# A graph layer with routed experts on one core: a register load moved ahead of a transpose, x added on GpSimd, last_blocks written as one loop, expert weights issued in two earlier places, experts adding into the output

## The chip, the cores and the metric

The kernel runs on one core of a Trainium2 chip. The metric is device time in microseconds. Three runs before the change took 2386.42, 2386.46 and 2386.47 us; their median is 2386.46 us. In the text PE is TensorE, DVE is VectorE, ACT is ScalarE, POOL is GpSimd and SP is SyncE, which here only issues DMAs.

## The reference, cut to what matters

x has 3125 nodes of 256 features, and there are 50,000 edges, sorted by their target node dst. Two transformer convolutions of four heads of 64 features follow each other, then a mixture of eight experts of which each node takes two.

```
def _tconv(x, src, dst, edge_attr, ...):
    q, k, v = x @ Wq + bq, x @ Wk + bk, x @ Wv + bv      # by head
    e = edge_attr @ We
    kj, vj = k[src] + e, v[src] + e
    logits = einsum('ehc,ehc->eh', q[dst], kj) / sqrt(C)
    a = softmax of logits over the edges of one dst      # segment max, exp, segment sum
    return segment_sum(vj * a, dst) + x @ Ws + bs        # x @ Ws + bs is "skip" below
x = x + tconv2(relu(tconv1(layernorm(x))))
z = layernorm(x)
x = x + sum over the top 2 experts of (gelu(z @ W1 + b1) @ W2 + b2)
```

## The kernel before, in words

The kernel runs in stages, each a block that all engines enter and leave together: setup_and_first (indices, the first layer norm and products), edge_pass 1, chain_pass 1, node_blocks "middle", edge_pass 2, chain_pass 2, last_blocks, route, experts. Nodes are held as 25 blocks of 128 rows.

**edge_pass** walks over 392 tiles of 128 edges, cut into 440 slots. Ten slots make a half, worked in five pairs, and a pass has 44 halves; half u of a buffer has parity par. Each engine has its own list of work, written out by hand in stage(u, ...), and semaphores tie the lists together. SP issues for the next half e_si (the source rows), e_drow twice and e_ft ten times (the edge features, each after the load of a tile number into a register), and then five stores of partial sums. POOL gathers the rows of k and v. PE makes e (L846), the rows of q (L859, L862), the sums (L874), and once per half turns the logits (L882) and the maxima (L890). Ahead of each rows-of-q product PE loads a window number into a register (window_of). For four of the five pairs the products of e are queued ahead of this load; for the first pair of a half the load stands behind turn_logits. DVE adds e to the gathered rows (L982), multiplies with q (L993), reduces (L1000), scans the maxima, and builds e_hotT from e_drow (L1039). ACT weighs and copies.

**chain_pass** joins the partial sums of nodes whose edges lie in several tiles. POOL gathers four sets of rows (L1105), and PE, DVE and ACT work on them; SP loads buffers for the stage that follows (L1094) ahead of that, and at its end stores out (L1097). In pass 2 the buffers are skip and x, which DVE adds at the end (L1169).

**node_blocks "middle"** makes from each block the second layer's k, v, q and skip. POOL copies a block's two row numbers (L529) and gathers its two partial rows (L533) into part, a buffer of two blocks; for block j it first waits until DVE has scaled block j-2. DVE's list is blocks_on(j): begin(j) takes the maximum of the two partials (L559 mx, L561 dm), back(j-3) adds the bias to the products of block j-3 (L592, outs, also two buffers), finish(j) scales, joins and adds skip. PE turns the block and makes the products (L658), and SP stores outs as soon as it is there (L508, L511).

**last_blocks** has a first sweep over 13 pairs of blocks: POOL gathers four rows (L1265), DVE joins them into x1 (L1280 to L1302) and takes the moments (L1306, L1309). SP waits for each pair and issues one expert's four weight DMAs, and stores x1 to acc. After the last pair Sqrt is taken once for all, and a second sweep over 25 blocks normalises on DVE (L1331), turns on PE (L1372), copies on ACT (L1362) and scores (L1380, L1336). SP stores z.

**route** sorts nodes by expert, mostly on DVE. **experts** has 57 tiles: POOL gathers z (L1568), PE, DVE and ACT compute, and POOL adds y into acc_table by an indirect DMA (L1577), each waiting for the one before it. At the end SP copies acc_table to out (L1696).

Of the kernel before, what the change touches and what calls it, by code (L numbers as in the profile page):

```python
# [20 lines left out]
P = 128  # L21
N, D, H, C = 3125, 256, 4, 64
NB = -(-N // P)
# [23 lines left out]
HUGE = 3e38  # L47
LOW = -1e30
# [35 lines left out]
def kernel_program(nc, a):  # L84
    with ExitStack() as ctx:
# [6 lines left out]
        tables.update(z=dram("z_table", (NP + P, D)), acc=dram("acc_table", (NP + P, D)))  # L92
# [15 lines left out]
        with ExitStack() as ahead:  # L108

            early = lambda name, shape: ahead.enter_context(nc.sbuf_tensor(name, shape, F32))  # L110
            k.update(skip=early("skip1", [P, NB, D]), w2nd=early("w2nd", [P, 2, 4 * D]),
# [3 lines left out]
                                             (k["bias2nd"], a["bias2"][None, :].to_broadcast([P, 4 * D]))))  # L115
# [3 lines left out]
        k.update(x1=keep("x1", [P, NB, D]), skip=keep("skip2", [P, NB, D]))  # L119
        chain_pass(nc, a, tables, k, 2, ((k["skip"], blocks(tables["skip"])), (k["x1"], blocks(a["x"]))),  # L120
                   add=(k["x1"], k["skip"]))
        k.update(w1=keep("w1", [P, XN, 2, XH]), w2=keep("w2", [P, XN, HC, D]), b1=keep("b1", [P, XN, XH]),
                 b2=keep("b2", [P, XN, D]), scores=keep("scores", [P, NB, XN]),
                 perm=keep("perm", [P, TX], U32), expert=keep("expert", [1, TX], I32))
        last_blocks(nc, a, tables, k)
        route(nc, k)
        experts(nc, a, tables, k)
# [321 lines left out]
def node_blocks(nc, a, tables, k, kind, beside=None):  # L449
# [4 lines left out]
    with ExitStack() as ctx:  # L454
# [9 lines left out]
        if gather:  # L464
# [6 lines left out]
            s_part = [sem(f"part{i}") for i in range(2)]  # L471
        if norm:
# [22 lines left out]
        def _(sp):  # L495
# [24 lines left out]
        def _(pool):  # L520
# [163 lines left out]
def edge_pass(nc, a, tables, k, layer):  # L684
# [5 lines left out]
    with ExitStack() as ctx:  # L690
# [144 lines left out]
        def _(te):  # L835
# [14 lines left out]
            def queries(u, par, p):  # L850

                pair = u * PAIRS + p
                window = window_of(te, u, 0, p)
# [38 lines left out]
            def stage(u, par, half2, has_a, has_c):  # L892
                if isinstance(u, int) and u == 0:
                    for p in range(2):
                        features(0, 0, 0, p)
                    queries(0, 0, 0)
                if has_c:
                    turn_maxima(u)
                for p in range(PAIRS):
# [171 lines left out]
def chain_pass(nc, a, tables, k, layer, ahead, add=None):  # L1071
# [3 lines left out]
    with ExitStack() as ctx:  # L1075
# [657 lines left out]
```

## Time and profile before

| | us |
|---|---|
| median of three runs | 2386.46 |
| profiled execution | 2384.22 |
| its span, first to last instruction | 2382.1 |
| edge_pass 1, edge_pass 2 | 776.0, 777.4 |
| node_blocks "middle" | 130.2 |
| last_blocks | 135.1 |
| route | 34.4 |
| experts, without the last copy | 290.0 |
| the last copy | 12.8 |

| engine | busy us (share of the span) |
|---|---|
| PE | 1963.8 (82%) |
| DVE | 1674.9 (70%) |
| ACT | 1362.0 (57%) |
| POOL | 1220.3 (51%) |

A stage's time is the stretch between its first instruction and that of the next stage. Busy time is the union of an engine's instructions. "Issue" as the end of an idle time means that the engine waited for nothing that the profile shows. Work that overlaps is counted on each engine, so busy times do not add up to the span.

### The profile page before, as it was taken

The page shows a single profiled execution, that of the slowest core. Times are in us where ns is not written, and L with a number is a line of the kernel's source. Part 1 is how long each engine was busy: PE and PEld are TensorE (multiplying, and loading weights), DVE is VectorE, ACT ScalarE, POOL GpSimd, SP SyncE. Part 2 cuts the span into 40 slices and gives each one's busy share as a digit, 9 for nine tenths or more (in the row PEclk, how much of TensorE's full clock was granted, in tenths as well). Part 3 has the DMA queues.
Part 4 walks back from the last instruction along what each step waited for, and adds up shares of the span by engine and source line. Part 5 has one row for each costly group of instructions (what it writes and reads, how often), then busy time and mean ns, then how long its engine had stood idle before and what let it go on. Part 6 is the DMA issues. An engine that isn't in the chain of part 4 may idle for free. (4 is left out here: it accounts for less than half of the span.)

```text
span 2382.1 us, 52883 instructions
## 1 busy us (share of the span) xinstructions
PE 1963.8 (82%) x9157; PEld 1203.4 (51%) x9158; DVE 1674.9 (70%) x2842; ACT 1362.0 (57%) x4886; POOL 1220.3 (51%) x1259
## 2 busy tenths in 40 slices
PE   5959999999999995687999999999999501499994
PEld 2435555555555553334555555555555301466663
DVE  7848888888888883685888888888888456622221
ACT  1318787888787884122887888787888401121110
POOL 4345565656565561453655556565665053045553
PEclk9979999999999996798999999999999555599997
DMA  5578888888888884466888888888888476123333
GB/s 160 160 177 252 254 253 253 250 258 251 252 255 253 249 257 132 120 174 206 255 248 250 252 254 252 252 254 246 256 251 255 147 204 191 39 50 57 55 55 85
DMA packets 346598, 480.96 MB, mean 202 GB/s; under 512 B 65992, under 2 KB 279697, under 8 KB 346484
## 3 DMA queue, kind: packets, MB, share of 16 engines
q0 software_dynamic: 87648, 238.07, 37.7%
q1 hardware_dynamic: 258900, 242.35, 32.9%
q8 instruction: 16, 0.26, 0.0%
q14 instruction: 34, 0.28, 0.0%
HBM read 402.70 MB, written 97.79 MB: 210 GB/s over the span
## 5 line engine op out<-in xcount | busy, mean ns | idle before, releaser
L827 POOL DMA_INDIRECT e_work<-kv_table,e_si x880 | 895.5, 1018 | 647.4 <-PE e_ps_s L874 422.0
L846 PE MATMUL e_ps_e<-e_we,e_ft 112*128 112x256 f32 x3520 | 885.4, 395 | 42.0 <-DMA e_ft<-in_ft 40.7
L925 ACT ACTIVATE e_work<-e_work 128x64 f32<-128x64 f32 x3520 | 888.4, 335 | 11.4
L846 PEld LDWEIGHTS e_ps_e<-e_we,e_ft 112*128 112x128 f32 x3520 | 638.3, 191 | 257.1 <-issue 174.0
L982 DVE TENSOR_TENSOR e_work<-e_work,e_ps_e 128x1024 f32<-128x1024 f32 x440 | 535.2, 1216 | 33.4 <-PE e_ps_e L846 16.7
L993 DVE TENSOR_TENSOR e_prod<-e_work,e_ps_q 128x512 f32<-128x512 f32 x440 | 301.8, 686 | 166.7 <-issue 117.8
L859 PE MATMUL e_ps_q<-q,e_hotT 64*128 x880 | 306.1, 428 | 71.5 <-issue 70.2
L943 ACT COPY e_q_odd<-q 64x256 f32 x440 | 176.9, 402 | 244.3 <-issue 185.7
L874 PE MATMUL e_ps_s<-e_work,e_seg 128*64 128x264 f32 x1760 | 298.9, 419 | 12.1 <-issue 12.1
L862 PE MATMUL e_ps_q<-e_q_odd,e_hotT 64*128 64x256 f32 x880 | 306.6, 428 | 0.0
L1000 DVE TENSOR_REDUCE e_lg<-e_prod 128x8 f32<-128x512 f32 x440 | 299.9, 682 | 3.0
L859 PEld LDWEIGHTS e_ps_q<-q,e_hotT 64*128 64x128 f32 x880 | 129.8, 185 | 221.6 <-issue 221.6
L935 ACT COPY e_res<-e_ps_s 128x264 f32<-128x264 f32 x440 | 159.7, 363 | 76.0 <-PE e_ps_s L874 75.7
L874 PEld LDWEIGHTS e_ps_s<-e_work,e_seg 128*64 128x64 f32 x1760 | 88.4, 136 | 161.8 <-issue 153.9
L1663 ACT ACTIVATE x_hid<-x_ps_t 128x512 f32<-128x512 f32 x57 | 34.0, 597 | 215.0 <-PE x_ps_t L1623 211.7
L1577 POOL DMA_INDIRECT acc_table<-x_y,x_rows x57 | 90.4, 1585 | 103.9 <-DMA acc_table<-x_y,x_rows 86.2
L1686 DVE TENSOR_TENSOR x_pre<-x_ps_h,b 128x512 f32<-128x512 f32 x57 | 39.4, 692 | 146.0 <-PE x_ps_h L1613 146.0
L862 PEld LDWEIGHTS e_ps_q<-e_q_odd,e_hotT 64*128 64x128 f32 x880 | 129.8, 185 | 0.0
L1613 PE MATMUL x_ps_h<-w,x_zT 128*128 x228 | 114.2, 625 | 16.2 <-ACT x_zT L1657 10.4
L1633 PE MATMUL x_ps_y<-w,x_hid 128*128 x456 | 107.8, 379 | 0.8 <-ACT x_hid L1663 0.8
L1633 PEld LDWEIGHTS x_ps_y<-w,x_hid 128*128 128x128 f32 x456 | 86.7, 190 | 37.0 <-issue 28.1
L1372 PE MATMUL l_turn<-ident,l_z 128*128 128x128 f32 x25 | 11.4, 455 | 107.8 <-DVE l_z L1331 107.8
(260 smaller groups left out, 1677.3 us busy)
## 6 DMA issues: line engine op xcount, KB each, us to landing
e_ft<-in_ft SPq DMA_DIRECT2D x880, 112.0 KB, 3.5
partials<-e_res SPq DMA_DIRECT2D x440, 132.0 KB
e_drow<-local_dst SPq DMA_DIRECT2D x176, 80.0 KB
e_work<-kv_table,e_si POOLq DMA_INDIRECT x880
kv_table<-first_outs SPq DMA_DIRECT2D x25, 256.0 KB
skip<-skip_table SPq DMA_DIRECT2D x2, 3200.0 KB, 15.0
kv_table<-middle_outs SPq DMA_DIRECT2D x25, 256.0 KB
w<-in_w1x SPq DMA_DIRECT2D x8, 512.0 KB
```

Source lines behind the costliest of these rows:

```text
L827: nc.gpsimd.indirect_dma_start(work[:, par, i, p, KAT:SLOT], None, tables["kv"], bass.IndirectOffsetOnAxis(si[:, par, g:g + 1], 0), bounds ...
L846: mm = nc.tensor.matmul(ps_e[:, pair_slot(par, p), i], ft[:, par, i, p, c], we[:, c], start=(c == 0), stop=(c == 1))
L859: nc.tensor.matmul(ps_q[:, 0, 0:D], hotT[half_rows(0), par, p], k["q"][half_rows(0), ds(window, 1)].rearrange("p o d -> p (o d)"), start=T ...
L862: mm = nc.tensor.matmul(ps_q[:, 1, 0:D], hotT[half_rows(1), par, p], q_odd[half_rows(1), p], start=True, stop=True)
L874: mm = nc.tensor.matmul(ps_s[i * WIN:(i + 1) * WIN, pair_slot(par, p), 0:ROW], seg[:, par, i * PAIRS + p], work[:, par, i, p, 0:ROW], star ...
L925: mul = nc.scalar.activation(row[:, h * HW:h * HW + C], row[:, VAT + h * C:VAT + (h + 1) * C], ACT.Copy, scale=row[:, h * HW + C:(h + 1) * ...
L935: nc.scalar.copy(res[:, par, p], ps_s[:, pair_slot(par, p), 0:ROW]).then_inc(s_res, 1)
L943: nc.scalar.copy(q_odd[half_rows(1), p], k["q"][half_rows(1), ds(window, 1)].rearrange("p o d -> p (o d)")).then_inc(s_odd, 1)
L982: nc.vector.tensor_tensor(rows, rows, ps_e[:, pair_slot(par, p), :, None, :].to_broadcast([P, 2, 2, D]), ALU.add).then_inc(s_ee, 1)
L993: nc.vector.tensor_tensor(prod[:, pair_slot(par, p)], work[:, par, :, p, KAT:VAT], ps_q[:, :, 0:D], ALU.mult).then_inc(s_prod, 1)
L1000: nc.vector.tensor_reduce(own, prod[:, pair_slot(par, p)].rearrange("p t (h c) -> p t h c", h=H), AX.X, ALU.add).then_inc(s_lg, 1)
L1633: mm = nc.tensor.matmul(ps_y[:, s, 0:D], hid[:, s, c * P:(c + 1) * P], k["w2"][:, ds(e, 1), c].rearrange("p o d -> p (o d)"), start=(c == ...
```

## The change

It has six parts.

- edge_pass: the window number for the first pair of the next half is loaded into PE's register ahead of turn_logits.
- chain_pass: the loads for the next stage wait for the gathers; the store of out is issued from ACT's queue. Pass 1 loads x too. Pass 2 loads only skip (as x1) and then issues the first ten of 16 big expert weights, without waiting for them. The addition of x and skip is gone.
- middle: POOL adds x to the skip part of outs, three blocks behind its gathers, and SP's stores wait for that. So the skip table holds x + skip.
- last_blocks: one loop over pairs. POOL gathers three pairs ahead by the row numbers where they lie. ACT scales the first partial and normalises, DVE scales and adds the second. The deviations come in five batches of pairs. x1 goes to out instead of acc.
- route: SP issues the other six big weights and all 16 bias buffers.
- experts: PE and DVE wait for the weights at the start; the additions go to out, with rows past the end left out by a bounds check; the last copy is gone.

```diff
@@ chain_pass, called for pass 1 and pass 2
             chain_pass(nc, a, tables, k, 1, ((k["skip"], blocks(tables["skip"])), ...
-                                             (k["bias2nd"], a["bias2"][None, :].to_broadcast([P, 4 * D]))))
+                                             (k["bias2nd"], a["bias2"][None, :].to_broadcast([P, 4 * D])),
+                                             (k["x_in"], blocks(a["x"]))))
...
-        chain_pass(nc, a, tables, k, 2, ((k["skip"], blocks(tables["skip"])), (k["x1"], blocks(a["x"]))),
-                   add=(k["x1"], k["skip"]))
+        weights = expert_weights(a, k)
+        chain_pass(nc, a, tables, k, 2, ((k["x1"], blocks(tables["skip"])),), then=(weights[0:2 * WEIGHTS_EARLY], s_wx))
...
+            sp.wait_ge(s_in, 16 * CH)
             for buffer, source in ahead:
                 sp.dma_start(buffer[:], source).then_inc(s_ahead, 16)
-            sp.wait_ge(s_out, CH)
-            sp.wait_ge(s_m, 1)
-            sp.dma_start(tables["part"][NULL + 1:NULL + 1 + T]..., out[:]).then_inc(s_st, 16)
+            if then:
+                for buffer, source in then[0]:
+                    sp.dma_start(buffer, source).then_inc(then[1], 16)
@@ middle: SP's store, POOL
                 sp.wait_ge(s_out, j + 1)
+                if gather:
+                    sp.wait_ge(s_skip, j + 1)
...
+            def add_x(j, s):
+                wait_alone(pool, s_out, j + 1, s_ppassed)
+                own = outs[:, s, 3 * D:4 * D]
+                nc.gpsimd.tensor_tensor(own, own, block_of(k["x_in"], j), ALU.add).then_inc(s_skip, 1)
+
             def step(j, s, use):
                 if gather:
                     part_rows(j, s)
+                    if later(j, 3):
+                        add_x(j - 3, 1 - s)
...
-            each(pool, step)
+            each(pool, step, peel=2)
+            if gather:
+                for j in range(NB - 3, NB):
+                    add_x(j, j % 2)
@@ edge_pass, PE
                     if has_a and p + 1 < PAIRS:
-                        queries(u, par, p + 1)
+                        queries(u, par, p + 1, window_of(te, u, 0, p + 1))
+                    elif has_a and not is_last(u):
+                        window = window_of(te, u + 1, 0, 0)
+                        turn_logits(u, par)
+                        queries(u + 1, 1 - par, 0, window)
                     elif has_a:
                         turn_logits(u, par)
-                        if not is_last(u):
-                            queries(u + 1, 1 - par, 0)
@@ last_blocks, new lists of DVE, ACT and PE (bodies cut)
+    RP, RZ = 3, 6
+    BATCH = ((0, 3), (3, 6), (6, 9), (9, 11), (11, 13))
+    NORMED = ((),) * 4 + ((0,), (1,), (2,), (3,), (4,), (5,), (6, 7), (8,), (9, 10), (11, 12))
+            for p in range(NPAIR):                       # POOL
+                if p >= RP:
+                    pool.wait_ge(s_join, p - RP + 1)
+                ...                                      # four gathers into part[:, p % RP]
+            spread(0)                                    # DVE
+            for p in range(NPAIR):
+                if p + 1 < NPAIR:
+                    spread(p + 1)
+                join(p)                                  # waits s_first; 8 scalar_tensor_tensor of 65 columns
+                ...                                      # factors of the batch that ends here (reciprocal)
+                moments(p)
+                ...                                      # variances of the batch that ends with p
+                if p >= 2:
+                    for o in NORMED[p - 2]:
+                        score(o)
+            for p in range(NPAIR + 1):                   # ACT
+                if p >= 1:
+                    for o in NORMED[p - 1][-1:]:
+                        turned(o)                        # waits for PE's transposes of o
+                if p < NPAIR:
+                    first_scaled(p)                      # Exp, then 8 copies of 65 columns by a scale
+                ...                                      # deviations (Sqrt) of the batch that ends with p - 1
+                for o in NORMED[p]:
+                    normed(o)
+                    if o != NORMED[p][0]:
+                        turned(o - 1)
+            turned(NPAIR - 1)
+            turn(0)                                      # PE
+            for p in range(NPAIR):
+                if p + 1 < NPAIR:
+                    turn(p + 1)
+                products(p)
@@ route, SP; experts
+            for buffer, source in weights:
+                sp.dma_start(buffer, source).then_inc(s_wx, 16)
...
-                nc.gpsimd.indirect_dma_start(tables["acc"], bass.IndirectOffsetOnAxis(rows[:, s:s + 1], 0),
-                                             y[:, s % RING], None, compute_op=ALU.add).then_inc(s_add, 16)
+                nc.gpsimd.indirect_dma_start(a["out"], bass.IndirectOffsetOnAxis(rows[:, s:s + 1], 0),
+                                             y[:, s % RING], None, bounds_check=N - 1, oob_is_err=False,
+                                             compute_op=ALU.add).then_inc(s_add, 16)
...
+            te.wait_ge(s_wx, 16 * 4 * XN)
+            v.wait_ge(s_wx, 16 * 4 * XN)
             sp.wait_ge(s_add, 16 * TX)
-            sp.dma_start(a["out"], tables["acc"][0:N]).then_inc(s_out, 16)
-            sp.wait_ge(s_out, 16)
```

## Rows read from the trace of the kernel before

**Rows 1.** Stretches: from:to, length, busy us of PE, PEld, DVE, ACT, POOL, clock, DMA.

```profile
145.00:921.00 776.00, 718.81 (x3608) 440.93 (x3608) 636.51 (x924) 609.59 (x2245) 447.17 (x440) 0.98 0.84 247
...
961.40:1091.60 130.20, 98.95 (x250) 41.57 (x250) 95.55 (x225) 32.07 (x100) 56.63 (x75) 0.93 0.53 153
...
1909.80:2044.90 135.10, 30.51 (x150) 29.77 (x150) 78.58 (x219) 13.62 (x40) 56.78 (x65) 0.50 0.63 186
2044.90:2079.30 34.40, 6.81 (x54) 5.80 (x54) 28.31 (x50) 0.00 (x0) 1.00 (x9) 0.50 0.00 0
...
2369.30:2382.10 12.80, 0.00 (x0) 0.00 (x0) 0.00 (x0) 0.00 (x0) 0.00 (x0) 0.50 0.75 250
```

**Rows 2.** Waits of the whole run: who waited for whom, us, times, longest.

```profile
PE e_ps_q L859 <- issue: 70.2, 86, 1.4
...
DVE e_hotT L1039 <- DMA e_drow<-local_dst: 44.1, 36, 13.6
```

**Rows 3.** Timeline of SP's queue, both edge passes: start, length, instruction.

```profile
292.55 0.56 SPq L765 DMA_DIRECT2D e_si<-src_col  x1
...
873.00 0.56 SPq L765 DMA_DIRECT2D e_si<-src_col  x1
...
1703.40 0.56 SPq L765 DMA_DIRECT2D e_si<-src_col  x1
...
1823.71 0.56 SPq L765 DMA_DIRECT2D e_si<-src_col  x1
```

**Rows 4.** Waits of SP's queue, first from 145 to 300, then 1200 to 1836.

```profile
SPq L783 <- ACT e_res L935: 1.6, 2, 1.2
...
SPq L783 <- ACT e_res L935: 0.7, 1, 0.7
```

**Rows 5.** Timeline of DVE, the end of pass 1 and a half of pass 2.

```profile
887.49 1.21 DVE L982 TENSOR_TENSOR e_work<-e_work,e_ps_e 128x1024 f32<-128x1024 f32 x1
...
1715.67 1.21 DVE L982 TENSOR_TENSOR e_work<-e_work,e_ps_e 128x1024 f32<-128x1024 f32 x1
```

**Rows 6.** Timeline of the middle blocks, DVE and POOL; idle time and its end bracketed.

```profile
965.76 0.98 POOL L533 DMA_INDIRECT middle_part<-partials,middle_idx  x1 [0.81 <-POOL middle_idx L529]
967.04 0.95 POOL L533 DMA_INDIRECT middle_part<-partials,middle_idx  x1 [0.30 <-issue]
...
970.82 0.16 DVE L559 TENSOR_TENSOR middle_mx<-middle_part 128x4 f32<-128x4 f32 x1 [0.17 <-DMA middle_part<-partials,middle_idx]
...
980.16 1.22 DVE L592 TENSOR_TENSOR middle_outs<-middle_out,bias2nd 128x1024 f32<-128x1024 f32 x1 [0.81 <-PE middle_out L658]
...
983.70 0.15 DVE L559 TENSOR_TENSOR middle_mx<-middle_part 128x4 f32<-128x4 f32 x1
983.98 1.22 DVE L592 TENSOR_TENSOR middle_outs<-middle_out,bias2nd 128x1024 f32<-128x1024 f32 x1
...
1018.50 0.33 POOL L529 COPY middle_idx<-rows 128x2 uint32 x1 [1.27 <-DVE middle_scaled L570]
...
1075.22 0.16 DVE L559 TENSOR_TENSOR middle_mx<-middle_part 128x4 f32<-128x4 f32 x1 [0.20 <-DMA middle_part<-partials,middle_idx]
```

**Rows 7.** Groups by line: POOL's memset and its affine select of 1568 columns.

```profile
L1255 POOL MEMSET l_zero<- 128x256 f32 x1 | 0.3, 312 | 33.4 <-POOLq L1075 33.4
...
L235 POOL TENSOR_SCALAR_AFFINE_SELECT chain_mask<-chain_mask 98x1568 f32<-98x1568 f32 x1 | 1.5, 1514 | 0.1
```

**Rows 8.** Chain pass 1: timeline of POOL; DMA issues (count, size, us to landing).

```profile
926.69 0.97 POOL L1105 DMA_INDIRECT c_last<-partials,chain_rows  x1 [0.31 <-issue]
...
skip<-skip_table SPq DMA_DIRECT2D x2, 3200.0 KB, 15.0
```

**Rows 9.** ACT: eight scaled copies in a timeline; a table load by line.

```profile
1704.10 2.02 ACT L925 ACTIVATE e_work<-e_work 128x64 f32<-128x64 f32 x8
...
L1356 ACT ACT_TABLE_LOAD x1 | 1.3, 1283 | 0.0
```

**Rows 10.** DMA issues: the last copy (count, size, us to landing).

```profile
out<-acc_table SPq DMA_DIRECT2D x1, 3125.0 KB, 12.4
```

More of the change, by code:

```diff
@@ L1219, in _, with batch_of, batch_with @@
+        def batch_of(b):
+            return slice(2 * BATCH[b][0], min(2 * BATCH[b][1], NB))
+        def batch_with(p):
+            return [first <= p < end for first, end in BATCH].index(True)
         @block.sync
@@ L1270, in _ @@
         @block.vector
         def _(v):
[L1272 to L1282 removed]
+            c = Chain(v, s_vec)
@@ new lines, in spread @@
+            def spread(p):
+                w, s, ring = width(p), p % 2, p % RP
+                landed = sum(2 * width(o) for o in range(ring, p + 1, RP))
+                v.wait_ge(s_part[ring], 16 * landed)
+                if p >= 2:
+                    v.wait_ge(s_dm, p - 1)
+                c.after(nc.vector.tensor_tensor(mx[:, s, 0:w], part[:, ring, 0:w, 0, MAXAT:ROW],
+                                                part[:, ring, 0:w, 1, MAXAT:ROW], ALU.max))
+                if p >= 2:
+                    v.wait_ge(s_sc, p - 1)
+                nc.vector.tensor_tensor(dm[:, s, 0:w], part[:, ring, 0:w, :, MAXAT:ROW],
@@ L1301, in step @@
                 rows = pair_of(x1, p)
-                c.after(nc.vector.tensor_tensor(rows, joined[:, 0:w], rows, ALU.add), alone=True)
-                if not (isinstance(p, int) and p == NPAIR - 1):
-                    spread(p + 1, 1 - s, use + s)
-                for i in range(w):
-                    ins = nc.vector.bn_stats(stats[:, i], block_of(x1, p * 2 + i))
-                c.after(ins, alone=True)
-                for i in range(w):
-                    ins = nc.vector.bn_aggr(mv[:, i], stats[:, i])
@@ L1339, in sweep, with moments @@
-            def sweep(j, s, use):
-                norm(j, s, use)
-                if later(j):
-                    score(j - 2, s % 2)
-            each(v, sweep, NB, RING)
-            score(NB - 2, 1)
-            score(NB - 1, 0)
-            v.wait_ge(s_score, NB)
+                nc.vector.tensor_tensor(rows, joined[:, 0:w], rows, ALU.add).then_inc(s_x1, 1)
+            def moments(p):
+                v.wait_ge(s_x1, p + 1)
+                for i in range(width(p)):
+                    ins = nc.vector.bn_stats(stats[:, i], x1[:, 2 * p + i])
+                c.after(ins)
+                for i in range(width(p)):
+                    ins = nc.vector.bn_aggr(mv[:, 2 * p + i], stats[:, i])
+                ins.then_inc(s_mv, 1)
@@ L1355, in _ @@
-            act.wait_ge(s_var, 1)
-            nc.scalar.activation(rs[:], var[:], ACT.Sqrt).then_inc(s_std, 1)
-            def step(j, s, use):
-                act.wait_ge(s_turn, j + 1)
-                if later(j):
-                    act.wait_ge(s_mm, j - 1)
-                nc.scalar.copy(zT[:, s], ps_turn[:, s, 0:D].rearrange("p (c n) -> p c n", c=2)).then_inc(s_zT, 1)
-            each(act, step)
+                act.wait_ge(s_sc, p + 1)
+                for i in range(w):
+                    for h in range(H):
+                        ins = nc.scalar.activation(scaled[:, s, i, h], part[:, ring, i, 0, head(h)], ACT.Copy,
+                                                   scale=sc[:, s, i, 0, h:h + 1])
@@ L1389, in _, with route @@
-            each(te, step, NB, RING)
-            products(NB - 1, 0)
-def route(nc, k):
+            turn(0)
+            for p in range(NPAIR):
+                if p + 1 < NPAIR:
+                    turn(p + 1)
+                products(p)
+def route(nc, k, weights, s_wx):
     with ExitStack() as ctx:
```

287 lines of the change are left out of this document (150 added, 137 removed).

## The prediction

> **What bounds the kernel now.** I read the table by stage first [rows 1]. One core runs its stages one behind the other, each closed by a wait of all engines: what a change is worth is found stage by stage, and the gains add. [rows 1] has the first edge pass (776.0 us; the second is like it), the middle node blocks (130.2), last_blocks (135.1), route (34.4) and the 12.8 us at the end in which no engine works. Then I read the waits, then the timelines of the stretches that the diff touches.
>
> *Edge passes.* TensorE (PE) looks like the bound: busy 718.81 of 776 us [rows 1], and before L859 it stands idle 70.2 us in 86 places with nothing to wait for, 0.82 us each [rows 2]. That is the register load which the change moves. But the reader should look at SP's queue [rows 3]. A half (one of the 44 rounds of a pass) costs SP one load of e_si, two of e_drow, ten of e_ft and five stores. From its e_si at 292.55 to that at 873.00 lie 34 halves, 580.45 us: 17.07 us each. In the second pass from 1703.40 to 1823.71 lie seven: 17.19 us each. Between 1200 and 1836 us SP waits for another engine once, 0.7 us [rows 4]. So SP runs free at 17.1 to 17.2 us, nobody holds it, and the others follow. Where they catch up, VectorE (DVE) waits for e_drow: 44.1 us in 36 places [rows 2].
>
> *Middle blocks.* From the first mx (L559) of block 4 at 983.70 to that of block 24 at 1075.22 are 20 blocks: 4.58 us each [rows 6]. DVE works almost without a gap, and GpSimd (POOL) gathers the partials of a block about 5 us before they are used.
>
> *last_blocks* is a chain of short steps on DVE (78.58 us busy in 135.1 [rows 1]): a first sweep over 13 pairs of blocks, then a second over 25 blocks. At the very end stands a copy of 3125 KB, 12.4 us [rows 10].
>
> **The change part by part.** Durations come from the profiled execution, 2384.2 us (span 2382.1); the median of the three runs, 2386.5, is 2.2 above it, which I add at the end.
>
> 1. *Register ahead of the turned logits.* If PE were the bound this would give up to 70 us. But SP's list of instructions in the pass is untouched, so SP stays at 17.07 and 17.19 us, and what PE gains per half becomes a longer wait for e_drow on DVE. Only two things are left. At the end of the first pass the others are late behind SP: the last join starts 14.5 us after its e_si (873.00 to 887.49), while 12.3 us are enough (1703.40 to 1715.67) [rows 3, 5]. That is 2.2 us. And SP's few early waits for e_res, 1.6 us before 300 [rows 4], can go, in the second pass perhaps as many. Between 0 and 7 us; I take -4.
>
> 2. *Chain passes.* The loads now start after the four gathers. In pass 1 the last gather starts at 926.69 [rows 8]. A second gather that meets no load is used 3.78 us after its start: 5.06 from the first gather to its use, less 1.28 [rows 6]. So the loads and PE start at 930.5. But the 3200 KB of x come on top of 4736 KB. At 250 GB/s (244 KB/us), as in the last copy [rows 1], 7936 KB need 32.5 us and end at 963.0, 2 us behind the old end of the stage; at 3200 KB in 15.0 us [rows 8] they end 6.5 us behind it. I take +2.5. In pass 2 the gathers meet no load either, by estimate up to 3 us; the addition of x on DVE lay beside PE and ACT work and gives nothing; and the store of c_out, now on ACT's queue, meets 8320 KB of x1 and weights: -0.5, between -3 and +3.
>
> 3. *x added on GpSimd in the middle blocks.* This is the dear one. POOL's list is now, for each block j: two gathers for j, then wait for outs of block j-3, then the add. DVE's list for the same j is: mx and dm of block j (they need the gathers of j), then outs of j-3, then the rest. So the gathers of j+1 stand behind an add that waits for an outs which DVE makes only once the gathers of j have landed. Before, they waited only for an early step of block j-1. It is a ring in which nothing overlaps, and its length is a sum [rows 6]:
>  - mx start to outs start 0.28 (983.70 to 983.98); outs 1.22.
>  - from DVE's result to POOL's start: 0.15, an estimate.
>  - the add of 128x256: no such row. Bounds [rows 7]: a memset of 128x256 takes 0.31, an affine_select of 1568 columns 1.51. I take 0.6, twice the nearest row, since it reads two inputs.
>  - index copy 0.33 and the wait behind it 0.81.
>  - first gather to mx, where mx waited for it: 5.06 (965.76 to 970.82).
> Sum 8.45 us in place of 4.58. The Trainium skill (GPSIMD Engine Reference, 3.1 Elementwise — side-by-side cycle accounting) gives a two-input add on GpSimd 2.6 cycles an element, by my estimate 0.56 us for 256; no row here shows it, and by it the sum would stay within 1 us of mine. The ring closes with block 4: outs of block 0 starts at 980.16, so mx of block 4 comes at 980.16 + 1.22 + 0.15 + 0.6 + 1.14 + 5.06 = 988.3 in place of 983.7, +4.6; twenty more rounds cost 20 x 3.87 = 77. With 2 us for a PE that now pauses in each block and is slower at the end: +84. SP's stores wait for the add too, but they have 8 us per block. With the add at 0.31 and a landing 0.3 shorter it is +72, with 1.51 and a landing 0.2 longer +107.
>
> 4. *last_blocks.* The two sweeps become one. What is left is set by three engines that come out alike.
>  - POOL: 50 gathers every 1.28 us (0.98 and 0.30 [rows 6]), 64, and 3.8 until the last is used: 68. They need no index copy and run three pairs ahead.
>  - DVE, busy 78.58 us before [rows 1], hands the normalising and the first scaling to ACT and writes eight multiply-adds of 65 columns in their place. I estimate 65; it cannot be over 78.
>  - ACT per pair: eight scaled copies 2.02 [rows 9]; exp, norm, the copy of the turned pair and the wait for PE's transposes, by estimate 2.8: 4.8, 13 pairs 62; and eight more table loads of 1.283 us [rows 9] than before: 72.
> Behind the last gather come the last join, the statistics, Sqrt, norm, transposes, products and score: 9 us by estimate. That is 77 from POOL and 81 from ACT; for three engines that hand each pair on I add 4: 85 against 135, -50, between -40 and -58. The weights that still load meet only the first gathers.
>
> 5. *Route and experts.* 6144 KB of weights are issued in route; at 244 KB/us that is 25 us beside a route of 34.40 us in which the DMAs rest [rows 1], so 0. If that cover failed, the experts would begin up to 10 us later. The additions go to out in place of acc and still wait one for the other as before; the bounds check falls in POOL's work beside that wait: 0, by estimate between -5 and +5. The last copy goes: -12.4.
>
> Sum: -4 + 2.5 + 84 - 0.5 - 50 - 12.4 = +19.6, so 2403.8 against 2384.2, and **2406 us** by the median. Slower.
>
> **Rivals.**
> - *PE is the bound of the edge passes after all.* For: 93% busy, idle 0.82 us per half. Against: SP waits for nobody. All 70 us in place of 4: 2340. Chance 0.06.
> - *The gathers stay hidden in the middle blocks*, and the result is faster. The place is the ring of part 3, and it decides at 4.58 us: if its round took no longer than DVE's own block, the 84 fall away: 2322. For: POOL is busy only 56.63 of 130 us there [rows 1]. Against: the way from gather to use alone is 5.06. Chance 0.06.
> - *ACT holds last_blocks.* It takes norm, scaling and copies in order, and waits for PE in the middle of each pair. If that wait, the table loads and DVE's steps do not overlap, a pair costs 8 us: 13 x 8 + 9 + 9 = 122, a gain of 13 only: 2443. Against: exp of the next pair needs only an early step of DVE. Chance 0.16. The Trainium skill (ScalarE: Activation LUTs, What ACT_TABLE_LOAD costs) puts a drain of 1.38 us behind each switch of table; the row here shows the load's 1283 ns alone. By that rule ACT would have 12 us more, and the time would be about 2418.
>
> **How the numbers follow.** My forecast has 0.72; its own range is 2386 to 2430. With the rivals at 2340, 2322 and 2443 the range for 8 in 10 is 2382 to 2445. Within 0.2% (4.8 us) a measurement of this kernel cannot tell a change from none. Faster: the two low rivals, 0.12, and 0.05 from the forecast's low end. Same: 0.09 of it. Slower: the rest, 0.74.
>
> **What would show it.** Part 1: SP's e_si still 17.1 to 17.2 us apart, no idle before L859 after the turned logits, and longer waits for e_drow; each pass within 4 us of 776. Part 3: the mx of the middle blocks some 8.5 us apart, each waiting for its gather, and that gather behind the add; the stage near 214 us. Under 150 us would break the forecast. Part 4: about 85 us, POOL nearly without gaps. Part 5: the last instruction is an addition. I am wrong if an edge pass loses more than 10 us, or the ring is hidden.

## The result and the profile after

The changed kernel takes 2421.97 us (median of 4 runs, 2420.62 to 2424.61) against 2386.44 us: 1.0157 times as long, interval 1.0143 to 1.0171. The forecast was 2406, slower, with a range of 2382 to 2445. The direction and the range held; of the sizes, two large ones were too kind and one small one too hard.

The profiled execution took 2420.62 us, its span 2418.9 (2384.2 and 2382.1 before). Here are its stages, each from its first instruction to that of the next: edge pass 1, chain pass 1, middle blocks, edge pass 2, chain pass 2, last_blocks, route, experts with the end. Columns are those of [rows 1].

```profile
144.43:919.67 775.24, 720.02 (x3608) 439.55 (x3608) 629.25 (x924) 611.54 (x2245) 453.45 (x441) 0.98 0.84 247
919.67:954.05 34.38, 21.02 (x96) 15.92 (x96) 12.67 (x34) 6.69 (x20) 3.87 (x5) 0.50 0.80 261
954.05:1182.00 227.95, 130.60 (x250) 54.16 (x250) 103.62 (x225) 32.05 (x100) 78.93 (x100) 0.81 0.30 87
1182.00:1961.44 779.44, 723.22 (x3608) 441.45 (x3608) 629.61 (x924) 610.44 (x2244) 450.32 (x441) 0.97 0.83 246
1961.44:1996.75 35.31, 21.03 (x96) 15.92 (x96) 12.67 (x34) 6.70 (x20) 3.88 (x5) 0.50 0.81 265
1996.75:2096.33 99.58, 33.49 (x150) 31.16 (x150) 62.61 (x256) 60.17 (x165) 49.21 (x51) 0.50 0.52 135
2096.33:2130.90 34.57, 6.82 (x54) 5.81 (x54) 28.34 (x50) 0.00 (x0) 1.02 (x9) 0.50 0.52 182
2130.90:2418.90 288.00, 247.91 (x1026) 166.03 (x1026) 63.65 (x114) 51.52 (x115) 152.72 (x141) 0.96 0.30 48
```

Cut in the same way, the kernel before has 777.1, 39.4, 130.5, 778.9, 39.0, 135.0, 34.5 and 302.7 (the stretches of [rows 1] leave out a microsecond or two between some stages). The table sets the change of each stage beside the term that the prediction gave it.

| stage | before us | after us | measured | predicted |
|---|---|---|---|---|
| setup | 145.0 | 144.4 | -0.6 | 0 |
| two edge passes | 1556.0 | 1554.7 | -1.3 | -4 |
| two chain passes | 78.4 | 69.7 | -8.7 | +2 |
| middle blocks | 130.5 | 227.95 | +97.4 | +84 |
| last_blocks | 135.0 | 99.6 | -35.4 | -50 |
| route | 34.5 | 34.6 | +0.1 | 0 |
| experts and last copy | 302.7 | 288.0 | -14.7 | -12.4 |
| sum | 2382.1 | 2418.9 | +36.8 | +19.6 |

Between the edge and the chain passes the boundary has moved a little. In the kernel before, a chain pass begins with SP's first load, 0.78 us ahead of the first gather (922.09 and 922.87; 1870.84 and 1871.61); in the changed kernel it begins with the gather. With the boundary at the first gather in both, the edge passes change by -2.8 us and the chain passes by -7.1.

All of the loss lies in the middle blocks. There the reader should look at one round, between two mx (L589, the line that was L559). This is the timeline of the changed kernel, GpSimd and VectorE.

```profile
1053.28 0.16 DVE L589 TENSOR_TENSOR middle_mx<-middle_part 128x4 f32<-128x4 f32 x1 [4.46 <-DMA middle_part<-partials,middle_idx]
...
1053.65 1.23 DVE L622 TENSOR_TENSOR middle_outs<-middle_out,bias2nd 128x1024 f32<-128x1024 f32 x1
...
1054.79 0.69 DVE L600 TENSOR_TENSOR middle_scaled<-middle_part,middle_sc 128x520 f32<-128x520 f32 x1
1055.13 0.93 POOL L560 TENSOR_TENSOR middle_outs<-middle_outs,x_in 128x256 f32<-128x256 f32 x1 [4.66 <-DVE middle_outs L622]
1055.51 0.83 DVE L603 TENSOR_TENSOR middle_scaled<-middle_scaled 128x260 f32<-128x260 f32 x1
1056.01 0.38 POOL L548 COPY middle_idx<-rows 128x2 uint32 x1
...
1057.20 0.98 POOL L552 DMA_INDIRECT middle_part<-partials,middle_idx  x1 [0.81 <-POOL middle_idx L548]
...
1062.31 0.16 DVE L589 TENSOR_TENSOR middle_mx<-middle_part 128x4 f32<-128x4 f32 x1 [4.51 <-DMA middle_part<-partials,middle_idx]
```

It is the ring that was forecast, link by link: mx waits 4.5 us for its gather; outs follows; the add waited 4.66 us for outs; the next gather starts only behind the add; mx of the next block comes 5.11 us after it. The first round under the add takes 10.44 us, the 20 behind it 8.72 to 9.35, 9.00 on average, against 4.58 before [rows 6]. TensorE, whose granted clock in this stage is 0.81 in place of 0.93, has no link in the ring: in these rounds outs starts right behind dm and does not wait for the products.

The edge passes show where TensorE's register load went. These are waits over the whole run, the two that answer to [rows 2]:

```profile
DVE e_hotT L1070 <- DMA e_drow<-local_dst: 109.8, 74, 12.5
...
PE e_ps_q L888 <- issue: 11.5, 28, 0.6
```

TensorE's idle 70.2 us became 11.5, and VectorE's wait for e_drow grew from 44.1 to 109.8: 59 us saved, 66 us waited. SP's e_si stay 17.08 and 17.21 us apart (28 halves each, from the rows below), as in [rows 3].

```profile
309.33 0.56 SPq L795 DMA_DIRECT2D e_si<-src_col  x1
...
787.43 0.56 SPq L795 DMA_DIRECT2D e_si<-src_col  x1
...
1345.99 0.56 SPq L795 DMA_DIRECT2D e_si<-src_col  x1
...
1827.84 0.56 SPq L795 DMA_DIRECT2D e_si<-src_col  x1
```

### The profile page after: what moved, and what is told of

The parts are those of the page before. It is cut to its first block and busy times, and to the rows that moved or that the text cites. A ratio compares the mean times of both kernels' runs of the same rounds, so it can differ in the third digit from the quotient of the medians.

```text
span 2418.9 us, 52772 instructions
## 1 busy us (share of the span) xinstructions
PE 2003.9 (83%) x9157; PEld 1216.7 (50%) x9158; DVE 1646.6 (68%) x2878; ACT 1412.4 (58%) x5011; POOL 1242.8 (51%) x1271
## 5 line engine op out<-in xcount | busy, mean ns | idle before, releaser
L888 PE MATMUL e_ps_q<-q,e_hotT 64*128 x880 | 306.3, 428 | 14.2 <-issue 11.5
L1646 POOL DMA_INDIRECT out<-x_y,x_rows x57 | 90.4, 1585 | 102.5 <-DMA out<-x_y,x_rows 70.4
L1757 DVE TENSOR_TENSOR x_pre<-x_ps_h,b 128x512 f32<-128x512 f32 x57 | 39.4, 692 | 144.3 <-PE x_ps_h L1683 144.3
L1070 DVE TENSOR_SCALAR e_hotT<-e_drow,own_n 128x640 f32<-128x640 bf16 x88 | 49.6, 563 | 109.9 <-DMA e_drow<-local_dst 109.8
L688 PE MATMUL middle_out<-w2nd,middle_zT 128*128 128x512 f32 x200 | 121.5, 766 | 0.0
```

What stands on the lines that cost most here:

```text
L688: mm = nc.tensor.matmul(ps_out[:, s, b], zT[:, s, c], w[:, c, b * 512:(b + 1) * 512], start=(c == 0), stop=(c == 1))
L888: nc.tensor.matmul(ps_q[:, 0, 0:D], hotT[half_rows(0), par, p], k["q"][half_rows(0), ds(window, 1)].rearrange("p o d -> p (o d)"), start=T ...
```

## The experiments

Each time stands beside the kernel before on the same chip, whose median was 2378 to 2385 us there. Stages are read from each run's own trace.

### The ring of the middle blocks

**The add one block later.** GpSimd adds x to block j-4 in place of j-3.

```diff
-                    if later(j, 3):
-                        add_x(j - 3, 1 - s)
+                    if later(j, 4):
+                        add_x(j - 4, s)
...
-                for j in range(NB - 3, NB):
+                for j in range(NB - 4, NB):
```

> The changed kernel, with GpSimd adding x to block j-4 behind the gathers of block j, in place of block j-3; the same instructions. Theory (the ring of waits): outs of j-4 is made one block earlier, before the gathers of j are needed, so the next gathers no longer stand behind an outs that waits for them. The round of the middle blocks falls from 9.03 us to VectorE's own 4.6 to 5.0, the stage from 227.9 to 132 to 142 us, the time from 2421 to about 2330 (2320 to 2342). Rival (the work of the add itself, 0.72 to 0.95 us on GpSimd, and the stores that wait for it): they are still there, so the stage stays over 190 us and the time over 2385.

Measured: 2334.8 us, 0.980 of before (0.977 to 0.983). The stage went from 227.95 to 141.5 us, the round to 5.02. The instructions are the same; only what stands behind what has changed. So the ring of waits is shown, and the rival falls. The round is still 0.44 us over the 4.58 of before, and the timeline tells why:

```profile
1035.13 0.73 POOL L560 TENSOR_TENSOR middle_outs<-middle_outs,x_in 128x256 f32<-128x256 f32 x1 [0.30 <-DVE middle_outs L622]
1035.22 1.20 DVE L600 TENSOR_TENSOR middle_scaled<-middle_part,middle_sc 128x520 f32<-128x520 f32 x1 [0.35 <-ACT middle_sc L649]
1036.45 0.43 DVE L603 TENSOR_TENSOR middle_scaled<-middle_scaled 128x260 f32<-128x260 f32 x1
```

The same multiplication and addition in the kernel before, where GpSimd adds nothing:

```profile
1017.63 0.70 DVE L570 TENSOR_TENSOR middle_scaled<-middle_part,middle_sc 128x520 f32<-128x520 f32 x1 [0.35 <-ACT middle_sc L619]
1018.36 0.43 DVE L573 TENSOR_TENSOR middle_scaled<-middle_scaled 128x260 f32<-128x260 f32 x1
```

Beside the add the multiplication takes 1.20 us in place of 0.70: that is about the 0.44 of the round. In the changed kernel's round above it was the add that came second (1055.13, behind the multiplication's start at 1054.79); it took 0.93 us, and the addition of 128x260 behind it 0.83 in place of 0.43.

**A small add.** Only 16 of the 256 columns of x are added.

```diff
-                nc.gpsimd.tensor_tensor(own, own, block_of(k["x_in"], j), ALU.add).then_inc(s_skip, 1)
+                nc.gpsimd.tensor_tensor(own[:, 0:16], own[:, 0:16], block_of(k["x_in"], j)[:, 0:16], ALU.add
+                                        ).then_inc(s_skip, 1)
```

> The changed kernel, with x added to 16 of the 256 columns only (the rest of x is left out in the middle blocks). Theory (the ring of waits): the round is a sum in which the add is one term; it loses about 0.7 of 9.03 us, to 8.3, the stage comes to about 211 us, the time to about 2405. Rival (the price of the add decides): the round falls under 5.5 us and the time to about 2330.

Measured: 2408.3 us (one run), stage 215.0, round 8.47. In the rounds, beside VectorE's work, an add of 16 columns still takes 0.40 to 0.50 us, so the term shrank by 0.5, not 0.7, and the round by as much (9.00 to 8.47). The ring holds with hardly any work in it. Behind the last gather, with VectorE idle, the small add takes about half of that, and the whole add of the changed kernel less than in the rounds too (one line from each):

```profile
1156.43 0.22 POOL L560 TENSOR_TENSOR middle_outs<-middle_outs,x_in 128x16 f32<-128x16 f32 x1 [2.98 <-DVE middle_outs L623]
```

```profile
1173.44 0.72 POOL L560 TENSOR_TENSOR middle_outs<-middle_outs,x_in 128x256 f32<-128x256 f32 x1 [4.97 <-DVE middle_outs L622]
```

### The edge passes: two bounds that come out alike

Three kernels, all made from the kernel before: the register load ahead alone; SP's stores of a half as two DMAs in place of five, with the same bytes; and both. The diff shows the stores; the counts in the waits for them change with it.

```diff
-            def store(u, par, p):
-                sp.wait_ge(s_res, u * PAIRS + (p + 1))
-                lo = u * (G * WIN) + 2 * p * WIN
-                rows = tables["part"][lo:lo + P] ...
-                sp.dma_start(rows, res[:, par, p]).then_inc(s_st[par], 16)
+            def store(u, par, p, end):
+                sp.wait_ge(s_res, u * PAIRS + end)
+                lo, n = u * (G * WIN) + 2 * p * WIN, (end - p) * P
+                rows = tables["part"][lo:lo + n] ...
+                sp.dma_start(rows.rearrange("(p e) w -> e p w", e=P), res[:, par, p:end]).then_inc(s_st[par], 16)
...
-                    for p in range(PAIRS - 2, PAIRS):
-                        store(u - 2, par, p)
+                    store(u - 2, par, PAIRS - 2, PAIRS)
...
-                    for p in range(PAIRS - 2):
-                        store(u - 1, 1 - par, p)
+                    store(u - 1, 1 - par, 0, PAIRS - 2)
```

> The kernel before, with the register load ahead of the turned logits alone. Theory (SP's queue, 17.07 to 17.19 us a half, holds the edge passes as closely as TensorE does): each pass keeps within 4 us of 776, the time is 2379 to 2386. Rival (TensorE alone is the bound): 0.8 us of 17.1 a half go, 70 us in all, the time is near 2316.

> The kernel before, with SP's five stores of a half made as two (the same bytes), and no other edit. SP's list gets some 1.8 us shorter a half, so SP would run at 15.3. Theory (two bounds that come out alike): TensorE with its register load, 16.3 us busy and 0.8 idle a half, still holds the pass at 17.0 to 17.1: the time is within 8 us of 2386. Rival (SP alone is the bound): about 1 us a half goes, the time falls by 60 us or more.

> The kernel before, with the register load ahead and with two stores a half in place of five. Theory (two bounds that come out alike; neither edit alone gains): together they free the pass down to TensorE's busy time, 16.4 to 16.6 us a half, each pass loses 25 to 30 us and the time comes to about 2330 (2322 to 2345). Rival (the bytes of the DMAs, at 250 GB/s, hold the pass): the time stays over 2375.

| kernel | us | ratio, interval | passes us | a half, us |
|---|---|---|---|---|
| before | 2383.1 | | 777.1, 778.9 | 17.07, 17.23 |
| register alone | 2376.2 | 0.997 (0.996 to 0.998) | 776.2, 777.4 | 17.10, 17.20 |
| fewer stores alone | 2366.5 | 0.993 (0.991 to 0.996) | 771.6, 768.8 | 16.95, 16.79 |
| both | 2324.8 | 0.975 (0.973 to 0.978) | 750.3, 750.5 | 16.41, 16.40 |

Alone the edits give 7 and 17 us, together 58. Edge pass 1 with fewer stores, and with both (one line from each kernel; the columns of [rows 1]):

```profile
144.31:915.86 771.55, 718.56 (x3608) 440.58 (x3608) 638.11 (x924) 609.06 (x2245) 444.92 (x440) 0.98 0.85 248
```

```profile
143.84:894.13 750.29, 717.39 (x3608) 439.26 (x3608) 628.52 (x924) 608.70 (x2245) 448.31 (x440) 0.98 0.87 255
```

TensorE has the same 718 us of work in both. With fewer stores alone it is still idle in front of the first queries (19.5 us between 300 and 880 us, 2.7 with both), while SP, which waited for nobody there before, now waits 42.8 us for results (e_res), in 34 halves: SP no longer holds the pass. With both, TensorE is busy 566.6 of these 580 us: now it is the bound. So SP held the pass at 17.1 to 17.2 us a half, TensorE with its register load close behind at 16.8 to 16.95, and an edit at one alone gets the difference only. Of the expectation for fewer stores "within 8 us" was too narrow: the two bounds are 0.1 to 0.4 us a half apart, not equal. The register alone, too, fell below its 2379 to 2386, by 3 us. That bytes at 250 GB/s hold the pass falls: with both they moved at 255. The traced passes of the register alone show 2.4 us in place of 7, because the traced execution took 2382.2 us, the longest of the nine; so its 17.10 and 17.20 us a half are, by estimate, 0.05 us above the median's.

### The chain passes

**The loads behind the gathers, alone**, in the kernel before:

```diff
+            sp.wait_ge(s_in, 16 * CH)
             for buffer, source in ahead:
                 sp.dma_start(buffer[:], source).then_inc(s_ahead, 16)
```

> The kernel before, with one wait more: in both chain passes SP issues its loads only when the four gathers have landed. Theory (the loads beside them are what makes the gathers late): TensorE starts 6.6 us after the start of the pass in place of 11.7, and each pass falls from 39 to 34 or 35 us: 9 us in all. Rival (the loads, some 244 KB a us, end last): a pass keeps 37 to 40 us, the more so pass 2, whose 6400 KB are followed by an addition of 6.8 us.

Measured: passes of 34.3 and 34.9 us in place of 39.4 and 39.0; 2378.4 us (one run) against 2384.9. The first transposes on TensorE, in the kernel before (pass from 922.09) and in this one (from 922.81):

```profile
933.77 0.81 PE L1112 MATMUL c_ps_t<-ident,c_last 98*4 98x98 f32 x4 [15.07 <-DMA c_last<-partials,chain_rows]
```

```profile
929.37 0.81 PE L1113 MATMUL c_ps_t<-ident,c_last 98*4 98x98 f32 x4 [10.73 <-DMA c_last<-partials,chain_rows]
```

From the first gather (922.87 and 922.81) it is 10.9 us before and 6.6 now, a gain of 4.3; the other 0.8 of the 5.1 is the boundary of the stage, which lies at SP's first load in the kernel before. In pass 1 the loads are hidden either way. In pass 2 the addition behind them ends at 1904.62, just ahead of the pass (1904.87): there they are no longer hidden by much.

### last_blocks

**The turned copies on VectorE.** The 13 copies of turned pairs go from ScalarE's list to VectorE's.

```diff
-                nc.scalar.copy(zT[:, s, 0:w], ps_turn[:, s, 0:w]).then_inc(s_zT, 1)      # ACT
+                nc.vector.tensor_copy(zT[:, s, 0:w], ps_turn[:, s, 0:w]).then_inc(s_zT, 1)   # DVE, behind the scores
```

> The changed kernel, with the copies of the turned pairs in last_blocks (13, 7.4 us on ScalarE) done by VectorE. Theory (ScalarE takes its work in order and waits for TensorE in the drain behind the last gather, 16.4 us of waits in these copies): last_blocks falls from 99.6 to about 88 us, the time from 2421 to about 2410 (2405 to 2414). Rival (the loads of tables, or the batches of the square root, set the drain): under 3 us are gained; VectorE's list gets longer, so it may even lose.

**No square root.**

```diff
-                nc.scalar.activation(rs[:, batch_of(b)], rs[:, batch_of(b)], ACT.Sqrt).then_inc(s_std, 1)
+                nc.scalar.activation(rs[:, batch_of(b)], rs[:, batch_of(b)], ACT.Copy).then_inc(s_std, 1)
```

> The changed kernel, with the five square roots of last_blocks replaced by copies (the root is left out, so the scale and the routing are others). Nine loads of tables of 1.283 us go from ScalarE. Theory (GpSimd's gathers set the pace until the last gather at 65 us of the stage, and only the loads behind it count: three, 3.9 us): last_blocks gains 3 to 7 us, the time comes to 2414 to 2418. Rival (ScalarE's whole list sets the stage): 11.5 us or more, the time under 2410.

The stage fell from 99.6 to 95.1 and to 92.7 us; the times were 2412.8 and 2411.0. The first gains 4.5 in place of some 11.6: between theory and rival, it decides little. The second gains 6.9, at the upper end of its theory (the time lies below the 2414 to 2418 expected, since the middle blocks were 2.8 us shorter in this trace too), while ScalarE's busy time fell by 12.1 (60.17 to 48.11): this fits the theory that not its whole list, but the part behind the last gather, counts.

**Six batches in place of five**, in the kernel of all gains (below).

```diff
-    BATCH = ((0, 3), (3, 6), (6, 9), (9, 11), (11, 13))
-    NORMED = ((),) * 4 + ((0,), (1,), (2,), (3,), (4,), (5,), (6, 7), (8,), (9, 10), (11, 12))
+    BATCH = ((0, 3), (3, 6), (6, 8), (8, 10), (10, 12), (12, 13))
+    NORMED = ((),) * 4 + ((0, 1), (2,), (), (3, 4), (5,), (6, 7), (), (8, 9), (10, 11), (12,))
...
```

With the batches the order of VectorE's turned copies and scores changes too.

> The kernel of all gains, with the square roots of last_blocks in six batches in place of five, so that three pairs (10, 11, 12) in place of four are normalised behind the last statistics and fewer wait when the last gather lands; one batch more costs two more loads of tables, 2.6 us on ScalarE. Theory (the pairs that wait behind the last gather make the drain, 2.4 us each through TensorE and the copies): last_blocks loses 2 to 5 us against the kernel of all gains. Rival (the loads of tables make it): it gains nothing, or gets 1 to 3 us longer.

Measured: the stage has 96.7 us against 95.7, the kernel 2270.5 against 2265.6 (most of these 5 us lie in stages that the edit does not touch). The theory of this run falls. The number is the rival's, but not for its reason: the trace has nine loads of tables in this stage, as many as before, so no load was added. The drain behind the last gather did get shorter, from 29.2 to 28.0 us; the last gather came later, 68.7 us behind the start of the stage in place of 66.4, as GpSimd waited longer for VectorE's joins (6.0 us in place of 3.9).

**No batches and no root**, in the kernel of all gains.

```diff
-    BATCH = ((0, 3), (3, 6), (6, 9), (9, 11), (11, 13))
-    NORMED = ((),) * 4 + ((0,), (1,), (2,), (3,), (4,), (5,), (6, 7), (8,), (9, 10), (11, 12))
+    BATCH = tuple((p, p + 1) for p in range(NPAIR))
+    NORMED = ((),) * 2 + tuple((p,) for p in range(11)) + ((11, 12),)
...
-                nc.scalar.activation(rs[:, batch_of(b)], rs[:, batch_of(b)], ACT.Sqrt).then_inc(s_std, 1)
+                nc.scalar.activation(rs[:, batch_of(b)], rs[:, batch_of(b)], ACT.Copy).then_inc(s_std, 1)
```

> The kernel of all gains, with the square root left out of last_blocks (a copy in its place, so the scale and the routing are others) and, since no table has to be loaded then, no batches: every pair is normalised two rounds behind its gathers. Theory (the work held back by the batches makes the drain: in the changed kernel 92 of the 150 matmuls of the stage lie behind the start of the last gather): the drain from the last gather to the end of the stage falls from 29.2 to 12 to 17 us, last_blocks from 95.7 to 78 to 84. Rival (the way from ScalarE through TensorE and back of each pair, whatever is held back): the drain keeps over 24 us and the stage over 90.

Measured: stage 94.1, drain 25.9, the kernel 2265.5 us (one run). The theory is missed again, the numbers are those of the rival (over 24 and over 90), and a third bound shows. These are stretches of the stage in this run:

```profile
1847.00:1880.00 33.00, 2.21 (x8) 1.43 (x8) 18.79 (x77) 13.57 (x52) 25.09 (x26) 0.50 0.64 166
1880.00:1915.00 35.00, 16.92 (x72) 14.52 (x72) 33.35 (x138) 19.92 (x72) 24.52 (x24) 0.50 0.70 185
1915.00:1941.00 26.00, 15.68 (x70) 14.38 (x70) 19.70 (x80) 8.65 (x27) 1.22 (x2) 0.50 0.33 99
```

In the middle stretch VectorE is busy 33.35 of 35 us, a pair every 5.84 us. It has the turned copies too, and with them its own list sets the pace: GpSimd waits for its joins, and the last gather starts 67.5 us after the first, in place of 65.7 in the kernel of all gains. This does not explain the drain, in which VectorE is busy 19.70 of 26 us. What one engine gives up another takes; none of the four runs brings the stage under 92 us.

### All gains together

The changed kernel, with x added by VectorE at the end of chain pass 2 as before, two stores in place of five, and the turned copies on VectorE.

```diff
-            chain_pass(..., ((k["x1"], blocks(tables["skip"])),), then=...)
+            chain_pass(..., ((k["scratch"], blocks(tables["skip"])), (k["x1"], blocks(a["x"]))), then=...,
+                       add=(k["x1"], k["scratch"]))
...
-                    if later(j, 3):
-                        add_x(j - 3, 1 - s)
```

> The changed kernel, with x added by VectorE at the end of chain pass 2 as before (no work of GpSimd and no x in the middle blocks), two stores a half in place of five on SP, and the turned copies of last_blocks on VectorE. From the stages measured so far: 144.4 of setup, 2 x 750.4 of edge passes, 34.4 and 36 of chain passes, 130.3 of middle blocks, 95 of last_blocks, 34.6 of route, 288 of experts: 2264 of span, 2265 in all. Theory (the stages add): 2255 to 2275. Rival (a gain in one stage is given back in another, as by the 3200 KB of x back in chain pass 2): over 2285.

Measured: **2265.6 us**, 0.952 of before (0.949 to 0.955): 119 us faster than the kernel before on the same chip. Its stages, in the order of the first table of rows, without route and experts:

```profile
143.79:895.68 751.89, 717.96 (x3608) 439.60 (x3608) 628.84 (x924) 608.69 (x2245) 448.62 (x440) 0.98 0.87 255
895.68:930.07 34.39, 21.03 (x96) 15.93 (x96) 12.67 (x34) 6.70 (x20) 3.87 (x5) 0.50 0.49 166
930.07:1060.51 130.44, 99.13 (x250) 41.65 (x250) 95.55 (x225) 32.09 (x100) 56.55 (x75) 0.93 0.53 153
1060.51:1806.76 746.25, 716.27 (x3608) 438.64 (x3608) 627.59 (x924) 607.09 (x2244) 449.47 (x440) 0.98 0.88 257
1806.76:1845.68 38.92, 21.03 (x96) 15.93 (x96) 19.49 (x35) 6.70 (x20) 3.87 (x4) 0.50 0.90 296
1845.68:1941.34 95.66, 34.00 (x150) 30.41 (x150) 69.70 (x269) 53.36 (x152) 50.26 (x51) 0.50 0.57 152
```

The stages add, within a microsecond of the expectation. Chain pass 2 gives back 3.6 of the 3.7 us that it had gained; edge pass 2, 4 us shorter than expected, made up for it. The addition of x is not what ends the pass: it is done at 1841.33, and the pass ends at 1845.68, when the store of c_out has landed.

```profile
1837.42 0.57 ACTq L1197 DMA_DIRECT2D partials<-c_out  x1
```

From this store to the next stage it is 8.3 us, in the changed kernel 4.6 (1992.15 to 1996.75). With 3200 KB of x ahead of them, the expert weights are still loading when the store goes out; that they hold it up fits the times, but no run shows it by itself.

## Why the prediction was right or wrong

1. **Edge passes, -4; measured -1.3.** Right in the mechanism: SP's queue held the pass and the time saved on TensorE became VectorE's wait for e_drow. The rival with 70 us was rejected for the right reason. Neither of the two small terms came, though: the last join of pass 1 starts 15.2 us after its e_si (872.53 to 887.77), 14.5 before and 12.3 forecast, and SP's early waits for e_res are 2.2 us, 1.6 before. And "SP runs free at 17.1 to 17.2 us, nobody holds it, and the others follow" hid that TensorE was only 0.1 to 0.4 us a half behind. The 2x2 of the experiments shows it; the trace of before, where TensorE was 93% busy, did not.

2. **Chain passes, +2; measured -8.7.** Wrong. The failing step is "At 250 GB/s (244 KB/us), as in the last copy [rows 1], 7936 KB need 32.5 us and end at 963.0", behind the old end of the stage: 7936 KB went out from 926.26, and SP saw them landed at 951.88. That is 310 KB/us, and earlier than the c_out store on which SP waited last (953.6). The rate of the last copy, from DRAM to DRAM [rows 1, 10], was taken for loads into SBUF. So the earlier start of TensorE, which the prediction had seen (930.5; it had been 933.77), was thought lost to the loads; the run with the loads behind the gathers shows it, 4.3 us in pass 1.

3. **Middle blocks, +84; measured +97.4.** The mechanism is the one forecast, and one run shows it by moving one wait. The round was mis-sized by 0.55 us, 9.00 in place of 8.45. In the round shown, of 9.03, the add has 0.93 in place of 0.6, the way from outs to the add 0.25 in place of 0.15, mx to outs 0.37 in place of 0.28, the index copy 0.38 in place of 0.33. Twenty rounds make 11 of the 13 us missed; the first round, 5.7 us longer than before in place of 4.6, is another one. The add was the one operation without a row; its value lay inside the bounds 0.31 and 1.51, nearer to the middle than to the nearest row. An add with nothing beside it takes 0.72 us (at 1173.44, where VectorE is idle), and the 25 have 0.90 on average: 0.2 of the miss is VectorE's work beside the add. The two sizes with VectorE idle, 0.22 us for 16 columns and 0.72 for 256, put some 2.1 ns on a column and leave, by estimate, 0.19 us that does not depend on the size. The estimate of 0.56 drawn from the Trainium skill (GPSIMD Engine Reference, 3.1 Elementwise — side-by-side cycle accounting) counted elements alone, 2.2 ns each: the trace agrees with the slope, and lies above the estimate by the fixed part.

4. **last_blocks, -50; measured -35.4.** Two of its terms held: the gathers' issue (65.4 us to the start of the last, 64 predicted) and VectorE's busy time (62.6; 65 predicted). ScalarE was busy 60.2 us; the 72 priced for it had waits in them. The failing step is "Behind the last gather come the last join, the statistics, Sqrt, norm, transposes, products and score: 9 us by estimate". Here are three stretches of the changed kernel, the last from the start of the last gather:

```profile
1997.00:2030.00 33.00, 0.00 (x0) 0.00 (x0) 18.89 (x75) 14.24 (x49) 24.98 (x27) 0.50 0.52 113
2030.00:2062.00 32.00, 12.99 (x60) 12.25 (x60) 28.16 (x115) 24.01 (x68) 22.78 (x24) 0.50 0.68 184
2062.00:2096.30 34.30, 20.50 (x92) 18.92 (x92) 15.56 (x69) 21.92 (x50) 1.19 (x1) 0.50 0.36 112
```

TensorE starts only at 2030, when the first batch of three pairs is normalised, and 92 of its 150 matmuls lie behind the last gather. It is not the last pair's chain alone that drains but the second half of more than seven pairs (a pair has 12 of these matmuls). The last mx came 8.7 us after the last gather's start, where 3.8 were priced, and the stage ended 25.5 us after that: 65.4 + 8.7 + 25.5 = 99.6, where 64 + 3.8 + 9 gave 77, and 8 more for ScalarE's longer list and for handing on made 85. One wait in the drain shows how it gets long:

```profile
2083.19 0.17 DVE L1335 TENSOR_SCALAR l_rs<-l_mv 128x3 f32<-128x3 f32 x1
...
2086.41 0.59 ACT L1409 COPY l_zT<-l_turn 128x512 f32<-128x512 f32 x1 [3.40 <-PE l_turn L1435]
2087.01 1.28 ACT L1390 ACT_TABLE_LOAD   x1
2088.30 0.21 ACT L1390 ACTIVATE l_rs<-l_rs 128x3 f32<-128x3 f32 x1
...
2088.55 0.18 DVE L1339 RECIPROCAL l_rs<-l_rs 128x3 f32<-128x3 f32 x1 [5.03 <-ACT l_rs L1390]
```

The last variances are there at 2083.36, but ScalarE takes its list in order: it first waits 3.40 us for TensorE's turned pair, copies it and loads a table, and VectorE waits 5.03 us for the root. That is the wait which the rival "ACT holds last_blocks" named; its price of 122 us was too high all the same. What makes the whole drain as long as it is, the runs settle in part only: moving the copies to VectorE gains 4.5, leaving out the square root and its loads 6.9, and with both away, and the batches too, VectorE sets the pace up to the last gather and a drain of 25.9 us is left, whose cause stays open. The drain of 1.38 us at each switch of table, from the Trainium skill (ScalarE: Activation LUTs, What ACT_TABLE_LOAD costs), does not show: the load at 2087.01 ends at 2088.29, and the root starts at 2088.30.

5. **Route and experts, -12.4; measured -14.6.** The weights are hidden in route, the copy of 12.4 us is gone, and the bounds check costs nothing that can be seen. The remaining 2.3 us are no more than the stage differs between traces of the same experts (300.0 to 302.7 us with the old ones, 286.9 to 290.6 with the new).

The errors partly cancel: +13.4 and +14.6 against -10.7 and -2.3, with +2.7 and -0.5 for the rest; together the 17 us between +19.6 and +36.8. That the miss is no larger is luck in part: the chain passes, wrong in their mechanism, took back 11 of the 28 us by which the middle blocks and last_blocks were underpriced.

## What to carry to other kernels

- Before work is put into an engine's list, write down what that engine's next instruction feeds. A wait for a consumer's result in front of that consumer's next input closes a ring, and the price is the whole way round, not the work: here 97 us, of which one block of lag gives 86 back.
- A queue that runs free does not prove that the engine behind it has room. Compare their periods: where two come out within 3%, only both edits together pay.
- When two sweeps become one loop with batches, count what is left when the last input lands, not the last item's chain alone.

## What the runs showed of the hardware

- VectorE and GpSimd slow each other. A multiplication of 128x520 takes 1.14 to 1.23 us in the run with the add one block later, where an add of 0.72 on GpSimd has just begun, and 0.70 alone: in the lines shown it loses 0.50 of the 0.64 us in which both run. Where VectorE had begun first, the multiplication kept its 0.69, the add took 0.90 to 1.01, and the addition of 128x260 that follows on VectorE 0.83 in place of 0.43. The Trainium skill (GPSIMD Engine Reference, 1. Specifications) says that GpSimd shares its SBUF interfaces with VectorE, with contention where VectorE's instruction reads two SBUF inputs. The trace agrees: both of the slowed VectorE instructions do.
- On GpSimd, with VectorE idle, an add of 128x16 takes 0.22 us, one of 128x256 0.72; in the rounds beside VectorE 0.40 to 0.50 and 0.90 to 1.01.
- Four gathers beside loads of 4736 KB reach TensorE 10.9 us after the start of the first (922.87 to 933.77); without loads 6.6 us (922.81 to 929.37).
- Loads of 7936 KB into SBUF took 25.6 us, 310 KB/us; the copy of 3125 KB from DRAM to DRAM 12.4 us [rows 10], 252 KB/us.
